# Tail scores in another bank, spread queries ahead of layer 0, a pause inside an expert's weight split, and six more filler matmuls, in a fused model on eight cores

## The chip, the cores and the metric

The kernel runs on all 8 cores of one Trainium2 chip. Each core works on 2 of 16 images and exchanges nothing with the others. The time is that of the slowest core, in device microseconds (us). Lower is better.

## The reference, cut to what matters

An image gives 16 patch tokens (layer norm over 3840 shifted pixels, then a projection to 192), and 128 text tokens follow, so a sequence has T = 144 tokens of width 192. Then come four residual steps, each on a layer norm of its input:

```python
...
h = h + _L0_attn_ref(_layernorm(h, axis=-1), ...)   # causal attention, 12 heads of 16
h = h + _L0_ffn_ref(_layernorm(h, axis=-1), ...)    # top-2 low-rank experts on q, k, v, then attention
h = h + _L1_attn_ref(_layernorm(h, axis=-1), ...)   # as the kernel uses it: two softmax maps over pairs of heads
h = h + _L1_ffn_ref(_layernorm(h, axis=-1), ...)    # 8 experts, top 2, SwiGLU of width 384, and one shared expert
...
```

The inputs are float32, and the last step's products are made in float32 accuracy from split operands (below).

## The kernel before, in words

A core holds its N = 288 tokens with the width on the partitions (C = 2 chunks of R = 96). Each engine has its own instruction stream, written out by hand, with semaphore waits between them. There is no planner: the order of the calls in each block is the order of the work.

**Front.** TensorE multiplies the patches while their weights (`wtok`) arrive, then projects layer 0's keys and queries, first the text tokens and then the image tokens (L1022 to L1047). ScalarE copies the text part of q (`qt_copied`, L421) and the image part (`q_ready`, L423). VectorE makes masked keys `kbd`, one half per head parity, and signals `kbd_ready` (L656), then `k` (L657).

**Layers 0 and 1**, the loop over `l` on every engine (L461, L781, L1188), are attention for b = 0 and 1. An image's first 128 query rows go in three groups g of four heads: `scores_a` (TensorE, L1114), `maxima_a` (VectorE, L715), `exp_a` (ScalarE, L434), `transposes_a` (TensorE, L1140), and a copy out by VectorE (`transposed_a`, L733) or ScalarE (`transposed`, L451). Its last 16 query rows, the tail, are handled for all heads together: `queries_b` (VectorE, L726) spreads the 16 queries over the heads into `qbd`, `scores_b` (L1130) multiplies, `maxima_b`, `exp_b` and `normalise_tail` (L744) follow, `transposes_b` (L1148) turns the result, then `values` (L1172) and the output projection (L1258). Each image owns four of the eight PSUM banks. `SCORE_BANKS`, `TRANSPOSE_BANK`, `TAIL_SCORES` and `TAIL_T` (L69 to L71) say which of the four holds what. Because the tail scores share bank 0 with the transposes of group 0, `scores_b` waits for their copy (`pt_dve`, L1132).

**Layer norm** in layers 1 and 2 (L661 and L1057): means on TensorE, nine small VectorE steps for the inverse root (`rsqrt`, L570), each waiting for the one before, and a transpose on TensorE that spreads it (L1053). In layer 1 a top-2 choice (`top2`, L677) and a low-rank product follow.

**Layer 2** ("mix") is done on VectorE and TensorE together, on 96 tokens at a time.

**Experts.** There are E1 = 9 experts of JE = 3 blocks. A weight is split in two parts, one rounded to fp32r and one the rest. GpSimd does this for experts 0 to 4 in the shadow of layers 0 and 1: `rounded(e)` (L380) is six casts, `rests(e)` (L359) is twelve subtractions. In front of expert 3 (`LATE_SPLIT`, L391) it waits for `adrep_ready`, which VectorE gives in layer 1 (L797). ScalarE and VectorE do experts 5 to 8 inside the last phase (L537, L915). SyncE loads expert e's weights into one of two buffers, from expert 2 on after `w_split` says that expert e - 2 is split (L335). In the last phase TensorE runs `hidden(j)`, ten matmuls of 288 columns, and `down(j)`, five, for 27 blocks j. For each block ScalarE takes the silu, VectorE multiplies by the up product (L904) and by the gate weight (L908), ScalarE rounds, VectorE takes the rest (L912).

**Fillers.** `keep_clock(n, bk)` (L961) issues n bf16 matmuls of 512 columns into a bank that nobody reads.

Of the kernel before, what the change touches and what calls it, by code (L numbers as in the profile page):

```python
# [22 lines left out]
ALU = mybir.AluOpType  # L23
# [5 lines left out]
T = TI + TT  # L29
HD = D // H  # L30
C, R = 2, 96
# [11 lines left out]
LATE_SPLIT = 3  # L43
# [26 lines left out]
TRANSPOSE_BANK = [0, 3, 1]  # L70
TAIL_SCORES, TAIL_T, SPREAD_T, VALUES = 0, 3, 0, 2  # L71
# [10 lines left out]
def program(nc, a, out):  # L82
    ctx = ExitStack()
    with ctx:
# [87 lines left out]
        def part(n_rows, first, pattern=None, **sizes):  # L172
# [70 lines left out]
        split_step, w_rounded, w_split, w_rounded_act = (  # L243
            sem(n) for n in ("split_step", "w_rounded", "w_split", "w_rounded_act"))
        gate_done, up_done, silu_done, up_used, hid_ready, hidhi_ready, hidlo_ready, down_done = (
            sem(n) for n in ("gate_done", "up_done", "silu_done", "up_used", "hid_ready", "hidhi_ready",
                             "hidlo_ready", "down_done"))
        b_half, out_ready, stored = sem("b_half"), sem("out_ready"), sem("stored")
# [67 lines left out]
        def _(sp):  # L316
# [9 lines left out]
            sp.dma_start(masks, a["masks"]).then_inc(ld_masks, 16)  # L326
            for l in range(3):
                for t, n in layer[l]:
                    if t.shape[0] == R + 1:
                        sp.dma_start(t[0:R], a[n][0:R]).then_inc(ld_l[l], 16)  # L330
                    else:
                        sp.dma_start(full(t), a[n]).then_inc(ld_l[l], 16)
                for t, n in biases[l]:
                    sp.dma_start(t[R:R + 1, 0], a[n][R:R + 1, 0]).then_inc(ld_l[l], 16)
            for e in range(E1):  # L335
                if e >= 2:
                    sp.wait_ge(w_split, e - 1)
                sp.dma_start(raw_a[:, e % 2], a["wgu_a"][:, e]).then_inc(ld_raw[e % 2], 16)
                sp.dma_start(raw_b[:, e % 2], a["wgu_b"][:, e]).then_inc(ld_raw[e % 2], 16)
                sp.dma_start(raw_d[:, e % 2], a["wdn"][:, e]).then_inc(ld_raw[e % 2], 16)  # L340
# [8 lines left out]
        def _(pool):  # L349
# [9 lines left out]
            def rests(e):  # L359
# [11 lines left out]
                pool.wait_ge(split_step, 2 * e + 1)  # L371
                for n in range(2):
# [16 lines left out]

            for e in range(SLOTS):  # L390
                if e == LATE_SPLIT:  # L391
                    pool.wait_ge(adrep_ready, 1)
                rounded(e)
                pool.wait_ge(w_rounded, e + 1)
                rests(e)
# [3 lines left out]
        def _(act):  # L399
# [61 lines left out]
            for l in range(2):  # L461
                if l == 1:
                    square(l)
                    gate(0)
                    act.wait_ge(q_done, 2)
# [63 lines left out]
            def rounded(j):  # L529
                act.wait_ge(hid_ready, j + 1)  # L530
# [28 lines left out]
        def _(dve):  # L559
# [80 lines left out]

            def masked_keys(part_of, src, m):
# [15 lines left out]
            cp(img_of_both(k), img_of_both(ps[0:R, 2:4, 0:N])).then_inc(k_ready, 1)  # L657
            nc.vector.memset(coef[:, 0:H], 1.0 - LAMBDA_INIT)
# [66 lines left out]

            def queries_b(b):  # L726

                for c in range(C):
                    ins = tt(qbd[:, b, c], q[:, c, b * T + 128:(b + 1) * T].unsqueeze(1).to_broadcast([R, HC, TB]),
                             head_q[:, :].unsqueeze(2).to_broadcast([R, HC, TB]), ALU.mult)  # L730
                ins.then_inc(qbd_ready[b], 1)
# [49 lines left out]
            for l in range(2):  # L781
# [112 lines left out]
            def hidden(j):  # L894
# [609 lines left out]
```

## Time and profile before

| | |
|---|---|
| median of 3 runs | 212.8 us (211.83 to 212.84) |
| the profiled execution's own time | 212.37 us |
| its span on the slowest core, core 5 | 210.6 us |
| spans of the eight cores | 205.4 to 210.6 us |
| TensorE, VectorE, ScalarE, GpSimd busy on core 5 | 195.7, 141.1, 72.1, 47.2 us |
| mean granted TensorE clock, core by core | 0.947 to 0.997 of full speed |

The span runs from the first to the last instruction of a core. A granted clock of 1.0 is 2.4 GHz and 0.5 is 1.2 GHz. TensorE's busy time contains the fillers, so it doesn't say how much of the time is useful. As the result is that of the slowest core, a stretch of half clock on one core counts in full, and a gain on the seven others counts for nothing until that core has gained too.

### The profile page before, as it was taken

The numbers are of one execution on the slowest core, as the hardware profiler recorded it, in microseconds if no ns is written. First come the engines' busy times: TensorE is split into PE (matmuls) and PEld (weight loads), VectorE is DVE, ScalarE is ACT, GpSimd is POOL, SyncE is SP. The second block draws the span as 40 slices with busy tenths as digits, with TensorE's granted clock in tenths as the row PEclk, the third lists the DMA queues.
The fourth block names the chain that finished last, engine by engine and source line by source line (L and its number), as shares of the span: only waits on it lengthen the run. The fifth ranks groups of instructions, "written<-read, shape, count | busy, mean of one in ns | idle before, by whom it ended". The sixth has DMA issues, their size and how long they took to land.

```text
span 210.6 us, 3767 instructions; the slowest of 8 cores (205.4 to 210.6 us)
## 1 busy us (share of the span) xinstructions
PE 195.7 (93%) x1409; PEld 154.9 (74%) x1409; DVE 141.1 (67%) x366; ACT 72.1 (34%) x237; POOL 47.2 (22%) x101
## 2 busy tenths in 40 slices
PE   7788999998999899789999998999999999999992
PEld 2454666676775565556767898875899999999991
DVE  0866534738445546885547999935686997898563
ACT  2211332664110025782104001012536663764330
POOL 4000008999940089960000000000000000000000
PEclk9999965558999999999999999999999999999998
DMA  5999993061432000605000000000000056000001
GB/s 144 277 321 247 220 298 136 5 205 26 184 118 87 0 3 0 205 17 193 0 0 3 0 0 3 0 0 3 0 0 3 10 199 205 3 0 0 3 0 42
DMA packets 7591, 16.64 MB, mean 79 GB/s; under 512 B 1524, under 2 KB 2740, under 8 KB 7574
## 3 DMA queue, kind: packets, MB, share of 16 engines
q1 hardware_dynamic: 7158, 16.22, 25.4%
q10 hardware_dynamic: 416, 0.20, 0.5%
q8 instruction: 11, 0.18, 0.3%
q14 instruction: 6, 0.05, 0.1%
HBM read 16.19 MB, written 0.22 MB: 78 GB/s over the span
## 4 chain that ended last, share of the span: by engine, by line
PE 65%; DVE 22%; DMA 6%; SPq 2%; issue 2%; ACT 1%; DVEq 0%; ACTq 0%
DMA work<-in_wtok 6%; PE ps L964 6%; PE ps L1123 4%; DVE work L292 4%; PE ps L1361 3%; PE ps L1365 3%; PE ps L1364 3%; PE ps L1108 3%; PE ps L1363 3%; DVE work L310 3%; PE ps L1362 3%; PE ps L1144 2%; PE ps L1183 2%; PE ps L1018 2%; PE ps L1258 2%; PE ps L1376 2%
## 5 line engine op out<-in xcount | busy, mean ns | idle before, releaser
L964 PE MATMUL ps<-filler 128*128 128x512 bf16 x95 | 26.1, 397 | 1.5 <-POOL ones_d L353 1.3
L440 ACT ACTIVATE work<-ps,nmax 128x128 f32<-128x128 f32 (+1 forms) x48 | 18.4, 526 | 16.5 <-DVE nmax L717 16.5
L527 ACT ACTIVATE work<-ps 128x288 f32<-128x288 f32 x27 | 11.0, 412 | 24.3 <-PE ps L1365 24.3
L964 PEld LDWEIGHTS ps<-filler 128*128 128x128 bf16 x95 | 9.2, 103 | 11.5 <-issue 3.7
L1361 PE MATMUL ps<-y_hi,wa_hi 128*128 128x288 f32 x54 | 16.6, 307 | 0.4 <-DVE work L900 0.4
L1365 PE MATMUL ps<-y_lo,wb 128*128 128x288 f32 x54 | 15.9, 295 | 0.0
L904 DVE TENSOR_TENSOR work<-work,ps 128x288 f32<-128x288 f32 x24 | 10.8, 452 | 7.6 <-PE ps L1365 7.3
L1364 PE MATMUL ps<-y_hi,wb 128*128 128x288 f32 x54 | 15.9, 294 | 0.0
L1363 PE MATMUL ps<-y_hi,wa_lo 128*128 128x288 f32 x54 | 15.9, 294 | 0.0
L1362 PE MATMUL ps<-y_lo,wa_hi 128*128 128x288 f32 x54 | 15.9, 294 | 0.0
L385 POOL CAST wa_hi<-raw_a 128x384 fp32r<-128x384 f32 x10 | 5.1, 509 | 44.5 <-DMA raw_d<-in_wdn 29.7
L912 DVE TENSOR_TENSOR hid_lo<-work,hid_hi 128x288 fp32r<-128x288 f32 x27 | 12.2, 452 | 0.4
L1284 PE MATMUL ps<-const,work 96*96 96x96 f32 x120 | 11.2, 250 | 1.2 <-DVE work L310 0.8
L1284 PEld LDWEIGHTS ps<-const,work 96*96 96x96 f32 x120 | 10.7, 165 | 2.1 <-DVE work L310 1.0
L533 ACT CAST hid_hi<-work 128x288 fp32r<-128x288 f32 x27 | 11.5, 427 | 1.5 <-DVE work L908 1.0
L717 DVE TENSOR_REDUCE nmax<-ps 128x4 f32<-128x512 f32 (+1 forms) x12 | 8.5, 718 | 5.2 <-PE ps L1126 4.1
L908 DVE TENSOR_TENSOR work<-work,ps 128x288 f32<-128x288 f32 x24 | 10.9, 454 | 1.4
L440 ACT ACTIVATION_READ_ACCUMULATOR work<-ps,nmax 128x1 f32 x48 | 11.7, 244 | 0.0
L1123 PE MATMUL ps<-work,q 32*128 32x256 f32 (+1 forms) x48 | 11.3, 557 | 0.4 <-ACT q L423 0.4
L365 POOL TENSOR_TENSOR wa_lo<-raw_a,wa_hi 128x192 fp32r<-128x192 f32 x20 | 11.6, 609 | 0.4
L374 POOL TENSOR_TENSOR wb<-raw_b,wb 64x192 fp32r<-64x192 f32 x20 | 11.3, 593 | 0.4
L1361 PEld LDWEIGHTS ps<-y_hi,wa_hi 128*128 128x128 f32 x54 | 10.1, 187 | 0.6 <-DVE work L900 0.6
(265 smaller groups left out, 467.4 us busy)
## 6 DMA issues: line engine op xcount, KB each, us to landing
raw_a<-in_wgu_a SPq DMA_DIRECT2D x9, 384.0 KB, 3.1
raw_b<-in_wgu_b SPq DMA_DIRECT2D x9, 384.0 KB, 3.8
work<-in_wtok SPq DMA_DIRECT2D x5, 576.0 KB, 10.2
raw_d<-in_wdn SPq DMA_DIRECT2D x9, 288.0 KB, 4.2
w_qkv<-in_w_qkv SPq DMA_DIRECT2D x3, 432.0 KB, 11.0
work<-in_tok_x SPq DMA_DIRECT2D x1, 480.0 KB, 3.3
w_out<-in_w_out SPq DMA_DIRECT2D x2, 144.0 KB, 10.7
lora_b<-in_lora_b SPq DMA_DIRECT2D x1, 288.0 KB
```

Source lines behind the costliest of these rows:

```text
L365: tt(wa_lo[:, s, n, f], raw_a[:, r, n, f], wa_hi[:, s, n, f].bitcast(F32), ALU.subtract)
L440: ins = fn(pa[:, b, hh // HC, 0:KEYS[l], hh % HC], src, ACT.Exp, bias=nmax[:, b, hh:hh + 1], accum_out=total[:, b, hh:hh + 1])
L533: copy(hid_hi[:, j % 4], u_hid[:, j % 4]).then_inc(hidhi_ready, 1)
L912: tt(hid_lo[:, j % 4], u_hid[:, j % 4], hid_hi[:, j % 4].bitcast(F32), ALU.subtract)\
L964: mm(ps[:, bk, :], full(filler), filler[:, :].unsqueeze(1).to_broadcast([128, 4, 128]), start=True, stop=True)
L1123: ins = mm(dst, q[r, c, b * T:b * T + 128], kbd[r, c, :, b * T:b * T + KEYS[l]], start=True, stop=l > 0)
L1284: ins = mm(ps[0:R, 2 * i + c, 0:TR], prod[i][:, b * D + c * R:b * D + (c + 1) * R], ident[0:TR, 0:TR], start=b == 0, stop=b == terms - 1)
L1361: mm(dst, wa_hi[:, s, n, cols], y_hi[:, 0], start=True, stop=False)
L1362: mm(dst, wa_hi[:, s, n, cols], y_lo[:, 0], start=False, stop=False)
L1363: mm(dst, wa_lo[:, s, n, cols], y_hi[:, 0], start=False, stop=False)
L1364: mm(dst, wb[:, s, n, cols], y_hi[:, 1], start=False, stop=False)
L1365: mm(dst, wb[:, s, n, cols], y_lo[:, 1], start=False, stop=True).then_inc(done, 1)
```

## The change

1. **Banks.** The tail scores go into bank 3, and the transposes of group 1 into bank 0. `scores_b` no longer waits for `pt_dve`; `transposes_a` of group 1 does. For image 1, `scores_b` is issued ahead of the transposes of group 1.
2. **Queries.** VectorE makes layer 0's `qbd` right behind `k_ready`, ahead of the layer loop. Layer 1's stay where they were.
3. **GpSimd and loads.** SyncE issues expert 0's loads ahead of layer 1's weights and expert 1's ahead of layer 2's. GpSimd's first cast waits for `kbd_ready`. The wait for `adrep_ready` moves from the front of expert 3 into expert 2 (`PAUSED`), ahead of its last four subtractions. Expert 3's casts move to ScalarE, four instructions in layer 1 behind `gate(0)` and ahead of the copy to `disp_s`.
4. **Fillers.** One more ahead of the image projections, one behind them, and two in `transposes_b` of layer 0 for each image.
5. **Experts' hidden product.** VectorE multiplies the silu by the gate weight first, which needs no up product, and by the up product second; `up_used` now also says that `u_hid` is ready.
6. **End.** The last matmul into bank 7 goes ahead of that into bank 6, and the first of the three closing additions waits for it alone (`b_done`).

```diff
-LATE_SPLIT = 3
+PAUSED = 2
...
 SCORE_BANKS = [0, 2, 1]
-TRANSPOSE_BANK = [0, 3, 1]
-TAIL_SCORES, TAIL_T, SPREAD_T, VALUES = 0, 3, 0, 2
+TRANSPOSE_BANK = [0, 0, 1]
+TAIL_SCORES, TAIL_T, SPREAD_T, VALUES = 3, 3, 0, 2
...
+            def raw_in(e):
+
+                sp.dma_start(raw_a[:, e % 2], a["wgu_a"][:, e]).then_inc(ld_raw[e % 2], 16)
+                sp.dma_start(raw_b[:, e % 2], a["wgu_b"][:, e]).then_inc(ld_raw[e % 2], 16)
+                sp.dma_start(raw_d[:, e % 2], a["wdn"][:, e]).then_inc(ld_raw[e % 2], 16)
+
             for l in range(3):
+                if l:
+                    raw_in(l - 1)
                 for t, n in layer[l]:
...
-            for e in range(E1):
-                if e >= 2:
-                    sp.wait_ge(w_split, e - 1)
...
+            for e in range(2, E1):
+                sp.wait_ge(w_split, e - 1)
+                raw_in(e)
...
                 pool.wait_ge(split_step, 2 * e + 1)
+                if e == PAUSED:
+                    pool.wait_ge(adrep_ready, 1)
                 for n in range(2):
...
+            pool.wait_ge(kbd_ready, 1)
             for e in range(SLOTS):
-                if e == LATE_SPLIT:
-                    pool.wait_ge(adrep_ready, 1)
-                rounded(e)
-                pool.wait_ge(w_rounded, e + 1)
+                if e == PAUSED + 1:
+                    pool.wait_ge(w_rounded_gate, 4)
+                else:
+                    rounded(e)
+                    pool.wait_ge(w_rounded, e + 1 if e <= PAUSED else e)
                 rests(e)
...
                     gate(0)
+                    e = PAUSED + 1
+                    act.wait_ge(ld_raw[e % 2], 48 * (e // 2 + 1))
+                    for dst, src in ((wa_hi[:, e], raw_a[:, e % 2]), (wb[:, e], raw_b[:, e % 2]),
+                                     (da_hi[:, e], raw_d[:, e % 2, :, 0:DA]),
+                                     (db[:, e, :, 0], raw_d[:, e % 2, :, DA:D])):
+                        copy(dst, src).then_inc(w_rounded_gate, 1)
                     act.wait_ge(q_done, 2)
...
             def rounded(j):
-                act.wait_ge(hid_ready, j + 1)
+                act.wait_ge(up_used, j + 1)
...
             cp(img_of_both(k), img_of_both(ps[0:R, 2:4, 0:N])).then_inc(k_ready, 1)
+            dve.wait_ge(qt_copied, 1)
+            for b in range(G):
+                queries_b(b)
...
-                dve.wait_ge(q_ready, l + 1)
-                for b in range(G):
-                    queries_b(b)
+                if l == 1:
+                    dve.wait_ge(q_ready, 2)
+                    for b in range(G):
+                        queries_b(b)
...
-                dve.wait_ge(up_done, j + 1)
-                if e == 0:
-                    tt(u_hid[:, i], s_hid[:, i], ps[:, up_bank, 0:N], ALU.mult).then_inc(up_used, 1)
-                    dve.wait_ge(up_used, j + 1)
-                    dve.sem_inc(hid_ready, 1)
-                else:
-                    tt(t_hid[:, i], s_hid[:, i], ps[:, up_bank, 0:N], ALU.mult).then_inc(up_used, 1)
+                if e:
                     if j % JE == 0:
                         dve.wait_ge(comb_done, e)
-                    dve.wait_ge(up_used, j + 1)
-                    tt(u_hid[:, i], t_hid[:, i], ps[:, 4 + e % 2, 0:N], ALU.mult).then_inc(hid_ready, 1)
+                    step(tt(t_hid[:, i], s_hid[:, i], ps[:, 4 + e % 2, 0:N], ALU.mult))
+                dve.wait_ge(up_done, j + 1)
+                tt(u_hid[:, i], (t_hid if e else s_hid)[:, i], ps[:, up_bank, 0:N], ALU.mult).then_inc(up_used, 1)
...
             rest(NJ - 1)
+            dve.wait_ge(b_done, 1)
+            tt(o_ab[0:DB, 1], ps[0:DB, 7, 0:N], h3[0:DB, 1], ALU.add).then_inc(b_half, 1)
             dve.wait_ge(down_done, NJ)
-            tt(o_ab[0:DB, 1], ps[0:DB, 7, 0:N], h3[0:DB, 1], ALU.add).then_inc(b_half, 1)
...
-            keep_clock(2, 5)
+            keep_clock(3, 5)
...
             project_part(0, 1, img_of).then_inc(q_done, 1)
+            keep_clock(1, 5)
...
             def scores_b(l, b):
                 pe.wait_ge(qbd_ready[b], l + 1)
-                pe.wait_ge(pt_dve[b], 2 * l + 1 if b == 0 else l + 1)
...
             def transposes_a(l, b, g):
                 pe.wait_ge(exp_done[b], NG * l + g + 1)
+                if g == 1:
+                    pe.wait_ge(pt_dve[b], 2 * l + 1 if b == 0 else l + 1)
...
+                if l == 0:
+                    keep_clock(2, bank(b, VALUES))
                 pe.wait_ge(lb_ready[b], l + 1)
...
                 scores_a(l, 1, 2)
+                scores_b(l, 1)
                 transposes_a(l, 1, 1)
-                scores_b(l, 1)
...
-                mm(ps[:, 6, 0:N], da_hi[:, s, jj, :], hid_lo[:, i], start=False, stop=last)
-                mm(ps[:, 7, 0:N], db[:, s, jj].rearrange("p m d -> p (m d)"), hid_lo[:, i], start=False, stop=last)\
-                    .then_inc(down_done, 1)
+                ins = mm(ps[:, 7, 0:N], db[:, s, jj].rearrange("p m d -> p (m d)"), hid_lo[:, i], start=False,
+                         stop=last)
+                if last:
+                    ins.then_inc(b_done, 1)
+                mm(ps[:, 6, 0:N], da_hi[:, s, jj, :], hid_lo[:, i], start=False, stop=last).then_inc(down_done, 1)
```

## Rows read from the trace of the kernel before

**Rows 1.** The page: span, and granted clock of core 5 in 40 slices.
```profile
span 210.6 us, 3767 instructions; the slowest of 8 cores (205.4 to 210.6 us)
...
PEclk9999965558999999999999999999999999999998
```

**Rows 2.** All cores: span and mean granted clock.
```profile
core 3: 207.1 us, clock 0.995
...
core 5: 210.6 us, clock 0.947
...
core 7: 205.4 us, clock 0.997
```

**Rows 3.** Page of core 2: granted clock in 40 slices.
```profile
PEclk9999999999995999799999999999999999999999
```

**Rows 4.** Output projections, first and last start: cores 7, 2 and 5 in turn.
```profile
L1258 PE MATMUL ps<-o,w_out x32: 286/286/342, 50.5 to 96.8; 96*96 96x144 f32 x32
L1258 PE MATMUL ps<-o,w_out x32: 286/286/343, 51.1 to 101.6; 96*96 96x144 f32 x32
L1258 PE MATMUL ps<-o,w_out x32: 286/286/343, 57.6 to 102.0; 96*96 96x144 f32 x32
```

**Rows 5.** Copy of layer 0's image queries, start: core 7, then core 1.
```profile
L423 ACT ACTIVATE q<-ps x1: 220/220/220, 27.1 to 27.1; 96x64 f32<-96x64 f32 x1
L423 ACT ACTIVATE q<-ps x1: 220/220/220, 29.3 to 29.3; 96x64 f32<-96x64 f32 x1
```

**Rows 6.** Core 7, VectorE in layer 0 in order of time: start, us, instruction.
```profile
32.77 1.67 DVE L729 TENSOR_TENSOR qbd<-q,const 96x96 f32<-96x96 f32 x4
34.36 1.27 DVE L717 TENSOR_REDUCE nmax<-ps 128x4 f32<-128x512 f32 x2
...
40.53 0.45 DVE L723 TENSOR_REDUCE nmax_b<-ps 96x2 f32<-96x288 f32 x1 [0.49 <-PE ps L1137]
```

**Rows 7.** Core 7, TensorE in layer 0: [idle before, released by].
```profile
36.38 0.46 PE L1135 MATMUL ps<-k,qbd 96*96 96x144 f32 x2 [0.92 <-DVE work L735]
...
40.91 0.81 PE L964 MATMUL ps<-filler 128*128 128x512 bf16 x3
...
42.85 0.51 PE L1159 MATMUL ps<-const,work 96*96 96x16 f32 x4 [0.51 <-DVE work L753]
```

**Rows 8.** Core 7, GpSimd: first casts of experts 0 and 1, expert 2's end.
```profile
31.87 0.50 POOL L385 CAST wa_hi<-raw_a 128x384 fp32r<-128x384 f32 x1 [29.02 <-DMA raw_d<-in_wdn]
...
41.26 0.50 POOL L385 CAST wa_hi<-raw_a 128x384 fp32r<-128x384 f32 x1 [0.17 <-POOL wb L374]
...
57.34 2.25 POOL L374 TENSOR_TENSOR wb<-raw_b,wb 64x192 fp32r<-64x192 f32 x4
```

**Rows 9.** Core 7, layer 1's inverse root: its first step, and TensorE behind it.
```profile
56.22 0.16 DVE L573 TENSOR_SCALAR var<-ps 96x3 f32<-96x3 f32 x1 [1.53 <-PE ps L1068]
...
59.85 0.45 PE L1053 MATMUL ps<-const,rs 96*96 96x96 f32 x3 [1.71 <-DVE rs L581]
```

**Rows 10.** Core 5, the same two instructions.
```profile
63.31 0.16 DVE L573 TENSOR_SCALAR var<-ps 96x3 f32<-96x3 f32 x1 [1.53 <-PE ps L1068]
...
65.07 0.44 PE L1053 MATMUL ps<-const,rs 96*96 96x96 f32 x3
```

**Rows 11.** Core 7, ScalarE in layer 1, and the longest cast of a weight.
```profile
67.75 0.40 ACT L467 COPY disp_s<-ps 128x288 f32<-128x288 f32 x1 [4.54 <-PE ps L1206]
...
L545 ACT CAST wa_hi<-raw_a x4: 835/836/837, 155.5 to 180.2; 128x768 fp32r<-128x768 f32 x4
```

**Rows 12.** Core 7, layer 1's tail scores of image 1 and what stood ahead.
```profile
84.68 0.81 PE L1144 MATMUL ps<-const,work 128*128 128x128 f32 x4
...
86.02 0.45 DVE L723 TENSOR_REDUCE nmax_b<-ps 96x2 f32<-96x288 f32 x1 [0.46 <-PE ps L1135]
```

**Rows 13.** Core 7, the last blocks and the closing additions.
```profile
200.39 0.40 PE L1376 MATMUL ps<-hid_lo,da_hi 128*128 128x288 f32 x1 [0.42 <-DVE hid_lo L912]
...
201.61 0.45 DVE L950 TENSOR_TENSOR work<-ps,work 64x288 f32<-64x288 f32 x1 [0.69 <-PE ps L1377]
```

More of the change, by code:

```diff
@@ L242, in program @@
             sem(n) for n in ("hi_ready", "lo_ready", "comb_ready", "comb_done"))
[L243 to L246, printed above, removed]
+        split_step, w_rounded, w_split, w_rounded_act, w_rounded_gate = (
+            sem(n) for n in ("split_step", "w_rounded", "w_split", "w_rounded_act", "w_rounded_gate"))
+        gate_done, up_done, silu_done, up_used, hidhi_ready, hidlo_ready, down_done = (
+            sem(n) for n in ("gate_done", "up_done", "silu_done", "up_used", "hidhi_ready",
                              "hidlo_ready", "down_done"))
-        b_half, out_ready, stored = sem("b_half"), sem("out_ready"), sem("stored")
+        b_done, b_half, out_ready, stored = sem("b_done"), sem("b_half"), sem("out_ready"), sem("stored")
         layer = [[(w_out[0], "w_out0"), (b_out, "b_out")],
@@ L334, in _ @@
                     sp.dma_start(t[R:R + 1, 0], a[n][R:R + 1, 0]).then_inc(ld_l[l], 16)
-            for e in range(E1):
-                if e >= 2:
-                    sp.wait_ge(w_split, e - 1)
-                sp.dma_start(raw_a[:, e % 2], a["wgu_a"][:, e]).then_inc(ld_raw[e % 2], 16)
-                sp.dma_start(raw_b[:, e % 2], a["wgu_b"][:, e]).then_inc(ld_raw[e % 2], 16)
-                sp.dma_start(raw_d[:, e % 2], a["wdn"][:, e]).then_inc(ld_raw[e % 2], 16)
+            for e in range(2, E1):
+                sp.wait_ge(w_split, e - 1)
+                raw_in(e)
             sp.wait_ge(out_ready, 1)
@@ L639, in _, with queries_b @@
             rsqrt(ps[0:NI, 7, G:G + 1], EPS, var[0:NI, 0:1], rs[0:NI, 0:1], rt[0:NI, 0:1]).then_inc(img_rs, 1)
+            def queries_b(b):
+                for c in range(C):
+                    ins = tt(qbd[:, b, c], q[:, c, b * T + 128:(b + 1) * T].unsqueeze(1).to_broadcast([R, HC, TB]),
+                             head_q[:, :].unsqueeze(2).to_broadcast([R, HC, TB]), ALU.mult)
+                ins.then_inc(qbd_ready[b], 1)
             def masked_keys(part_of, src, m):
@@ L724, in maxima_b @@
                     ALU.max, negate=True).then_inc(maxb_ready[b], 1)
[L726 to L731, printed above, removed]
             def transposed_a(l, b, g):
@@ L1375, in down @@
                 pe.wait_ge(hidlo_ready, j + 1)
-                mm(ps[:, 6, 0:N], da_hi[:, s, jj, :], hid_lo[:, i], start=False, stop=last)
-                mm(ps[:, 7, 0:N], db[:, s, jj].rearrange("p m d -> p (m d)"), hid_lo[:, i], start=False, stop=last)\
-                    .then_inc(down_done, 1)
+                ins = mm(ps[:, 7, 0:N], db[:, s, jj].rearrange("p m d -> p (m d)"), hid_lo[:, i], start=False,
[3 more added lines that the diff above has]
+                mm(ps[:, 6, 0:N], da_hi[:, s, jj, :], hid_lo[:, i], start=False, stop=last).then_inc(down_done, 1)
             def routed(e):
                 if e >= 3:
-                    pe.wait_ge(hid_ready, JE * (e - 1))
+                    pe.wait_ge(up_used, JE * (e - 1))
                 for i in range(NT):
```

## The prediction, written before the changed kernel was run

> **What bounds the kernel now.** I read the cores first, since the result is that of the slowest one. Core 5 took 210.6 us and core 7 only 205.4, with the same program; their mean granted clocks are 0.947 and 0.997 [rows 2]. In the page's slices core 5 stands at half clock, 1.2 GHz, from about 28 to 48 us, inside layer 0's attention [rows 1]. Then I looked for where the cores part. The output projections close layers 0 and 1, so their first and last starts are milestones [rows 4]. Core 5 reaches the first 7.1 us after core 7 (57.6 against 50.5). Core 2 loses nothing up to there, but takes 50.5 us between the two where core 7 takes 46.3: 4.2 us, and its slices show the half clock within that stretch [rows 3]. From the last projection on core 5 and core 7 run alike: 108.6 us of span are left on each. So two things make the result: the program at full clock, 205.4 us, and what the slowest core loses to the clock and to a late start.
>
> At full clock I then read core 7's stages in order of time. In layer 0 VectorE spreads the tail queries, 1.67 us, in front of image 1's two maxima, while ScalarE waits for these [rows 6], and TensorE waits 0.92 us for the copy out of bank 0 ahead of the tail scores [rows 7]. In layer 1's norm VectorE's inverse root takes 3.6 us from its first step to TensorE's transpose (56.22 to 59.85), and TensorE stands 1.71 us [rows 9]; GpSimd subtracts at the same time, until 59.6 [rows 8]. On core 5, which comes by after GpSimd has paused, the same steps take 1.8 us [rows 10]. The last phase is TensorE's own and hides VectorE, up to its last blocks [rows 13].
>
> **The change, part by part, at full clock (core 7).**
>
> Queries and banks, layer 0. The four products leave a place in front of image 1's maxima and stand at about 27.4 us, ahead of the first maxima. Taken out, they bring image 1's maxima forward by up to 1.6 us. Bounds: 0 and 1.67 us [rows 6]. I walk on: ScalarE's exponentials of image 1 start at about 33.6 instead of 35.1; with the wait of 0.92 us gone the tail scores of image 0 follow at once; but image 1's last scores need its first eight exponentials and the eight transposes ahead of them, so its last maxima end near 39.3, the tail scores near 39.5 and their maxima near 40.1, where they ended at 41.0. I take 0.9. The wait isn't gone but moved: group 1's transposes are late next if the copy is.
>
> What the moved products cost where they now stand. VectorE would otherwise wait for layer 0's first scores, six matmuls behind the copy of the queries at 27.1 [rows 5], so until about 28.5. At 0.42 us each (1.67 by 4 [rows 6], among GpSimd's casts), the products end near 29.0. The exponentials of group 1 depend on scores that come later (about 31.4), so up to about 0.5 us is covered: cost 0. If they cost 2.2 us, 0.1 to 0.5 us comes through.
>
> GpSimd. Its first cast waited until 31.87 for data [rows 8]; now the data come ahead of layer 1's weights, and it starts at `kbd_ready`, near 27.3. An expert takes 9.4 us (31.87 to 41.26). So experts 0 and 1 are split by 46.1, and expert 2 up to its pause by 53. The root at 55 us then runs alone: 3.63 - 1.76 = 1.9 us gained [rows 9, 10]. Bounds: 0 (a core that comes late has it already) and 1.9. TensorE's nine fillers there take about 2.1 us and the transpose comes behind them, so the root can't give more. On SyncE's queue three transfers now stand ahead of layer 1's eight and three ahead of layer 2's; the bytes are the same, all that feeds the first cast had landed by 31.87 before, and layer 1's weights have their first reader at 61: cost 0.
>
> Expert 3's casts, four on ScalarE: at most 4 x 0.84 = 3.4 us in an idle time of 4.54 us [rows 11]. Their data, asked for when expert 1 is split (46), are there by about 51. Queued behind them is the copy to `disp_s`, on which the whole low-rank product waits, so the cover is 1.1 us. Cost 0; if it fails, every microsecond comes through. After `adrep_ready` GpSimd has 2.2 us of expert 2 [rows 8], 6.5 of expert 3 (9.4 less six casts of some 0.5) and 9.4 of expert 4, 18 us, where it had 19: layer 1's attention meets the same neighbour as before. The last experts' loads on SyncE's queue, behind `w_split` 4 and 5, go out at much the same time: cost 0, covered by some 60 us.
>
> Layer 1's order. Image 1's tail scores go ahead of four transposes (0.81 us), so their maxima at 86.02 come up to 0.8 earlier [rows 12]. But VectorE, busy with the last group's maxima, stands only 0.46 us ahead of them, so 0.4. Bounds 0 and 0.46.
>
> Fillers. Three take 0.81 us [rows 7], 0.27 each. Two stand where TensorE waited 0.51 us for `lb` [rows 7]: even, cost 0. With the other two at about 27 us: 0.1 together. Bounds 0 and 1.6 (six of them with no cover).
>
> Last phase. Behind its first blocks TensorE waits nowhere but in the last ones, so the new order of the two products is hidden by the matmuls of two other blocks, and costs 0. In the last blocks TensorE waits 0.42 us for a rest behind both products [rows 13]; one of them goes ahead of the up product, which gives 0.3. The closing additions start one matmul earlier: 0.1. Sum 0.4, bounds 0 and 0.9 (both waits, 0.42 and one addition of 0.45).
>
> Sum for core 7: 205.4 - 0.9 - 1.9 - 0.4 - 0.4 + 0.1 = 201.9 us.
>
> **A rule to weigh.** Between VectorE and GpSimd the row shows: a root of nine tiny steps takes twice as long beside GpSimd [rows 9, 10]. The Trainium skill (SBUF — State Buffer, section "Who interferes with whom") says that an instruction of VectorE with both inputs in SBUF excludes one of GpSimd that reads SBUF, and that whichever starts first keeps the port for its whole length. By that rule the trace agrees, and it speaks against one half of this change: the moved products read two SBUF tiles and now start together with GpSimd's first casts.
>
> **From core 7 to the slowest core.** Core 3, hardly slowed (0.995), took 207.1: 1.7 us over core 7 for a late start [rows 2], and core 1 starts layer 0 even 2.2 later [rows 5]. I add 1.7: 203.6. What the clock still takes on the slowest core no row can tell: bounds 0 (cores 7 and 3) and 7.1 (core 5), or 11.3 if core 2's 4.2 comes on top. The change fills the waits of TensorE that stood ahead of these falls: four fillers in layer 0, one each at 25 and 27 us, just ahead of core 5's fall; the 1.71 us at the root, ahead of core 2's. I take 2.5, nearer to 0, since five of the eight cores had lost little. That gives 206.1 us of span. Around the span lie 212.37 - 210.6 = 1.8 us: 207.9. The profiled execution lies 0.4 under the median of the runs, so the forecast for the median is 208.3 us, 2.1% less.
>
> **Rivals.**
> (a) *One core still loses the whole stretch.* 201.9 + 7.1 + 1.8 = 210.8, with the late start 212.5. For it: three runs within 0.5% of each other, so some core is hit each time, and the fillers are few. Against: they stand where it begins.
> (b) *Slower: a core falls twice.* The fall of layer 0 (7.1) and that of layer 1 (4.2) on one core give 201.9 + 11.3 + 1.8 = 215.0. It decides from a loss of 9.1 us on. No core here shows both, and the change removes waits ahead of each.
> (c) *The early collision.* GpSimd's casts (0.50 us) and the moved products hold each other up, one cast per product, 4 x 0.50 on top of some 1 us of their own, so 1.5 us are late at the first maxima and 1 of them stays: 209.3. This is what the page's rule would make of it. For it: 0.42 us each among casts; against: they were slowed by less than a cast each.
> (d) *ScalarE's casts outrun their cover*, because expert 1 is split late or the top-2 steps are short: every microsecond past 1.1 delays layer 1; at 2 us late 210.3.
> (e) *It doesn't reach the slowest core*: a core with a fall in layer 0 passes the root alone anyway, and has only 0.9 + 0.4 + 0.4 less. 210.6 - 1.6 + 1.8 = 210.8, as (a).
>
> **How the numbers follow.** Forecast 0.62; (a) with (e) 0.20, a third of it within 0.5% of now; (b) 0.05; (c) 0.07; (d) 0.06. About 0.5% is what a measurement of this kernel can tell from no change: under 211.7 is faster. Faster 0.85, same 0.10, slower 0.05. Range: low 205.3 (203.6 + 1.8 with no loss at all, 205.4), high 211.5 (in the middle of (a), 210.8 to 212.5, so that at most 2 in 10 lie outside).
>
> **What would show it.** Right: on undisturbed cores the root takes 1.8 us, the first projection starts near 49.7 for a core that copies its queries at 27.1, and the second group of projections ends 44 us later; no half clock between 28 and 48 us on any core; the copy to `disp_s` still waits for TensorE; no wait of 0.42 us in the last blocks. Wrong: a granted clock of 0.5 through layer 0 on some core (a), the first maxima behind 29.5 us (c), ScalarE casting when the transposes for `disp_s` are done (d), or TensorE idle in the last phase.

## The result, and the profile after

The changed kernel takes 207.13 us, the median of four runs (206.61, 206.83, 207.44 and 212.22), where the kernel before took 212.82 beside it (211.83 to 213.52). The ratio is 0.974, with a 95% interval of 0.969 to 0.979. In some executions, with the change and without it, single cores lose much more to the clock (the longest spans, 216 us and more, stand in no profile); the ratios leave these out, the medians and the lists of times do not. A second measurement gave 206.42 against 214.09, ratio 0.964 (0.958 to 0.969). The forecast was 208.3, in a range of 205.3 to 211.5.

The page of the profiled execution (207.44 us) begins so; PEclk is the granted clock of its slowest core, core 0:

```profile
span 205.4 us, 3775 instructions; the slowest of 8 cores (202.6 to 205.4 us)
...
PEclk9999799999999999999999999999999999999998
```

Against [rows 1] the hole from 28 to 48 us is gone. What is left is one slice near 20 us. The view of the cores tells that this is now the exception:

```profile
core 0: 205.4 us, clock 0.989
...
core 3: 202.6 us, clock 0.998
...
core 7: 203.1 us, clock 1.000
```

The spread of 2.8 us lies in the front alone. Core 0 copies its queries 2.7 us after core 3, and then both run the same times. Here are core 3's copy and its output projections, in the form of [rows 4, 5], and after them core 0's copy:

```profile
L432 ACT ACTIVATE q<-ps x1: 220/220/220, 27.9 to 27.9; 96x64 f32<-96x64 f32 x1
L1277 PE MATMUL ps<-o,w_out x32: 286/286/342, 50.5 to 94.8; 96*96 96x144 f32 x32
```

```profile
L432 ACT ACTIVATE q<-ps x1: 221/221/221, 30.6 to 30.6; 96x64 f32<-96x64 f32 x1
```

From such rows of all eight cores I made this table of stages (us from one milestone to the next; the last two columns meet at the experts' first matmul and end at the second of the three closing additions):

| | copy of queries to first projection | first to last projection | to the experts | experts to the end |
|---|---|---|---|---|
| before, core 7 | 23.3 | 46.3 | 47.1 | 58.1 |
| before, all cores | 23.1 to 30.7 | 44.5 to 50.4 | 47.1 | 58.1 |
| after, all cores | 22.6 | 44.0 to 44.3 | 47.1 | 57.4 |

Against core 7 an undisturbed core gains 0.7 + 2.0 + 0.7 = 3.4 us. Core 7 is one of four that did not fall in layer 0; they took 23.1 to 23.7 us there, 23.4 on average. The disturbed ones gain what the half clock had taken: up to 8.1 us in layer 0 and up to 6.1 in layer 1's stretch.

Three stretches of core 3 in order of time (start, us, engine, instruction, idle time before and releaser). First layer 0:

```profile
28.06 1.67 DVE L659 TENSOR_TENSOR qbd<-q,const 96x96 f32<-96x96 f32 x4
28.07 0.60 POOL L392 CAST wa_hi<-raw_a 128x384 fp32r<-128x384 f32 x1 [25.22 <-DVE work L665]
...
30.03 0.68 DVE L742 TENSOR_REDUCE nmax<-ps 128x4 f32<-128x512 f32 x1
...
39.61 0.45 DVE L748 TENSOR_REDUCE nmax_b<-ps 96x2 f32<-96x288 f32 x1
...
40.12 2.26 POOL L370 TENSOR_TENSOR wa_lo<-raw_a,wa_hi 128x192 fp32r<-128x192 f32 x4
...
40.17 1.19 DVE L767 TENSOR_SCALAR pb<-pb,inv_b 96x144 f32<-96x144 f32 x2
41.50 0.99 DVE L771 TENSOR_TENSOR work<-pb,const 96x96 f32<-96x96 f32 x2
...
43.72 0.59 DVE L760 COPY work<-inv 128x192 f32<-128x192 f32 x1
...
44.27 2.26 POOL L381 TENSOR_TENSOR wb<-raw_b,wb 64x192 fp32r<-64x192 f32 x4
...
44.41 1.08 DVE L767 TENSOR_SCALAR pb<-pb,inv_b 96x144 f32<-96x144 f32 x2
45.64 1.00 DVE L771 TENSOR_TENSOR work<-pb,const 96x96 f32<-96x96 f32 x2
46.56 0.21 DVE L759 RECIPROCAL inv<-total 128x12 f32<-128x12 f32 x1
```

The moved products take 1.67 us for four beside GpSimd's first casts, as in [rows 6]. The first maxima start 2.1 us behind the copy; counted from core 7's copy at 27.1 that is 29.2, not behind the 29.5 of rival (c). The last tail maxima start 11.7 us behind the copy, where they stood 13.4 behind it [rows 5, 6]: 1.7 us came forward, and only 0.7 of it reached the projections. The last rows tell where to look for the rest: VectorE's small products stand beside GpSimd's subtractions now.

Then layer 1's root and the casts on ScalarE:

```profile
56.22 0.16 DVE L588 TENSOR_SCALAR var<-ps 96x3 f32<-96x3 f32 x1 [1.53 <-PE ps L1084]
...
57.98 0.44 PE L1069 MATMUL ps<-const,rs 96*96 96x96 f32 x3
...
61.24 0.81 ACT L479 CAST wa_hi<-raw_a 128x768 fp32r<-128x768 f32 x1
61.96 0.83 ACT L479 CAST wb<-raw_b 128x768 fp32r<-128x768 f32 x1
62.70 0.51 ACT L479 CAST da_hi<-raw_d 128x384 fp32r<-128x384 f32 x1
63.11 0.35 ACT L479 CAST db<-raw_d 128x192 fp32r<-128x192 f32 x1
65.88 0.40 ACT L482 COPY disp_s<-ps 128x288 f32<-128x288 f32 x1 [2.42 <-PE ps L1225]
```

The root takes 1.76 us, as alone on core 5 [rows 10], not 3.63 [rows 9], and the idle time of 1.71 us ahead of TensorE's transpose is gone. The casts end at 63.46, and ScalarE still waits 2.42 us for TensorE.

Last, the end:

```profile
197.78 0.40 PE L1395 MATMUL ps<-hid_lo,db 128*128 128x288 f32 x1
...
198.88 0.45 DVE L964 TENSOR_TENSOR work<-ps,work 64x288 f32<-64x288 f32 x1 [0.57 <-PE ps L1395]
199.25 0.44 DVE L966 TENSOR_TENSOR work<-ps,work 128x288 f32<-128x288 f32 x1
```

TensorE's wait of 0.42 us for the rest [rows 13] is gone.

### The profile page after: what moved, and what is told of

It is laid out like the page before. It is cut to its first block, busy times and chain, and to the rows that moved or that the text cites. A ratio compares the mean times of both kernels' runs of the same rounds, so it can differ in the third digit from the quotient of the medians.

```text
span 205.4 us, 3775 instructions; the slowest of 8 cores (202.6 to 205.4 us)
## 1 busy us (share of the span) xinstructions
PE 190.8 (93%) x1415; PEld 150.5 (73%) x1415; DVE 141.8 (69%) x366; ACT 73.6 (36%) x241; POOL 45.0 (22%) x95
## 3 DMA queue, kind: packets, MB, share of 16 engines
q1 hardware_dynamic: 7158, 16.22, 27.1%
## 4 chain that ended last, share of the span: by engine, by line
PE 61%; DVE 24%; DMA 7%; ACT 3%; SPq 3%; issue 2%; DVEq 0%; ACTq 0%
DMA work<-in_wtok 7%; PE ps L979 6%; DVE work L292 4%; PE ps L1380 3%; DVE work L310 3%; PE ps L1384 3%; PE ps L1383 3%; PE ps L1382 3%; PE ps L1381 3%; PE ps L1139 3%; PE ps L1202 2%; PE ps L1033 2%; PE ps L1124 2%; PE ps L1277 2%; PE ps L1105 2%; PE ps L1395 2%
## 5 line engine op out<-in xcount | busy, mean ns | idle before, releaser
L979 PE MATMUL ps<-filler 128*128 128x512 bf16 x101 | 29.6, 416 | 1.9 <-POOL ones_d L358 1.3
L979 PEld LDWEIGHTS ps<-filler 128*128 128x128 bf16 x101 | 10.1, 106 | 13.3 <-issue 5.7
L542 ACT ACTIVATE work<-ps 128x288 f32<-128x288 f32 x27 | 11.0, 412 | 24.3 <-PE ps L1384 24.3
L920 DVE TENSOR_TENSOR work<-work,ps 128x288 f32<-128x288 f32 x24 | 10.9, 453 | 8.1 <-ACT work L542 7.2
L922 DVE TENSOR_TENSOR work<-work,ps 128x288 f32<-128x288 f32 x27 | 12.2, 453 | 1.0 <-DVE work L920 0.2
L1380 PEld LDWEIGHTS ps<-y_hi,wa_hi 128*128 128x128 f32 x54 | 10.1, 187 | 0.6 <-DVE work L922 0.6
L392 POOL CAST wa_hi<-raw_a 128x384 fp32r<-128x384 f32 x8 | 4.2, 522 | 28.5 <-DVE work L665 27.9
L1381 PEld LDWEIGHTS ps<-y_lo,wa_hi 128*128 128x128 f32 x54 | 10.2, 188 | 0.0
```

The source lines that it names most:

```text
L922: tt(u_hid[:, i], (t_hid if e else s_hid)[:, i], ps[:, up_bank, 0:N], ALU.mult).then_inc(up_used, 1)
L979: mm(ps[:, bk, :], full(filler), filler[:, :].unsqueeze(1).to_broadcast([128, 4, 128]), start=True, stop=True)
L1380: mm(dst, wa_hi[:, s, n, cols], y_hi[:, 0], start=True, stop=False)
L1381: mm(dst, wa_hi[:, s, n, cols], y_lo[:, 0], start=False, stop=False)
```

## The experiments

Twelve kernels ran, in three groups, each group beside the kernel before on the same chip (214.09, 213.4 and 213.59 us). Diffs against the changed kernel have `-` for what it has.

**The same kernel again.**

> The changed kernel once more, as the measure for the others of this call. Expected: 206.5 to 208 us, an undisturbed core near 202.6 to 203.2 us of span, 22.6 us from the copy of layer 0's image queries to the first output projection, 44.3 us from the first to the last output projection, 57.4 us from the first expert matmul to the closing addition. At most one short stretch of half clock on one core in eight.

206.42 us, ratio 0.964 (0.958 to 0.969). Every core takes 22.6, 44.2 to 44.3, 47.0 to 47.1 and 57.3 to 57.4 us. Core 6 stands at half clock from 15.7 to 22.5 us and copies its queries at 31.4: again only the front parts the cores.

**Without the six fillers.**

```diff
-            keep_clock(3, 5)
+            keep_clock(2, 5)
             pe.wait_ge(y_ready, 2)
...
             project_part(0, 1, img_of).then_inc(q_done, 1)
-            keep_clock(1, 5)
...
-                if l == 0:
-                    keep_clock(2, bank(b, VALUES))
                 pe.wait_ge(lb_ready[b], l + 1)
```

> The changed kernel without its six new fillers. Theory A (the fillers hold the clock): half clock comes back inside layer 0 on one or more of eight cores, the slowest core loses 2 to 7 us, 209 to 213 us in all. Theory B (the clock is held because TensorE's waits ahead of the falls have gone, with the early queries, the free bank and the root without GpSimd): no half clock in layers 0 and 1, the time within 0.5 us of the changed kernel, or 0.1 less for the fillers left out.

210.93 us, the median of six (206.59 to 211.87). In five of them the slowest core took 208.4 to 209.9 us with a mean clock of 0.951 to 0.959; in the sixth no core was under 0.987. No ratio is given; by the medians it is 210.93 against 214.09. The mean clocks of the executions without a profile point the same way. The three profiled cores that stood at half clock through layer 0 have a mean of 0.947 to 0.959. Of the 456 readings of a core in kernels without the fillers 66 lie between 0.93 and 0.96, in 41 of 57 executions; of the 528 with them, in 66 executions, none does. Here are the page's clock of the slowest core, core 1, and the same two stretches of it, then of core 3 of the changed kernel. Columns of a stretch: its length, busy time of PE, PEld, DVE, ACT and POOL with counts, granted clock, DMA share, GB/s:

```profile
PEclk9999975559999999999999999999999999999999
```

```profile
25.00:28.50 3.50, 3.22 (x25) 2.27 (x23) 2.53 (x14) 0.81 (x2) 0.06 (x1) 1.00 1.06 220
29.10:46.20 17.10, 17.10 (x66) 11.52 (x64) 7.95 (x21) 8.83 (x45) 16.62 (x34) 0.50 0.59 160
```

```profile
25.00:28.50 3.50, 3.36 (x26) 2.34 (x26) 2.43 (x12) 0.81 (x2) 0.43 (x1) 1.00 1.03 242
29.10:46.20 17.10, 16.68 (x130) 11.82 (x128) 14.31 (x37) 12.08 (x60) 16.61 (x35) 1.00 0.55 141
```

In 17.1 us the core at half clock issues 66 matmuls where the other issues 130. Once fallen, it did not rise before 46 us. Its layer 0 took 28.8 us. Five other cores (0 and 2 to 5) fell for 3.4 us at 44.7 to 46.7, just where the two fillers of each image are gone, and took 23.0 to 23.1. Cores 6 and 7 did not fall and took 22.6, as with fillers. So the fillers cost nothing in layer 0, and they hold the clock there, as theory A has it.

**The fillers alone**, put into the kernel before.

```diff
+            keep_clock(1, 5)
...
+                if l == 0:
+                    keep_clock(2, bank(b, VALUES))
                 pe.wait_ge(lb_ready[b], l + 1)
```

(and `keep_clock(3, 5)` for `keep_clock(2, 5)`.)

> The kernel before with the six new fillers and nothing else. Theory A: no half clock inside layer 0 on any core, but still at about 62 us (layer 1's root) on some; slowest core 208 to 209 us of span, 2 us under the kernel before. Theory B: falls as before, in layer 0 too, 212 to 213 us. Both: an undisturbed core keeps 46.3 us between first and last output projection.

213.26 us, ratio 0.998 (0.994 to 1.002): nothing. Yet no core stood at half clock in layer 0 (22.7 to 23.8 us, 23.4 on average). The loss moved: cores 0 and 7 fell at 63 us for 6.8 us and core 2 at 64 for 3.4. Theory A has the clock right and the time wrong: the slowest core took 211.3 us, not 208 to 209. Core 0's stretches:

```profile
60.00:63.00 3.00, 1.31 (x7) 0.58 (x7) 2.36 (x5) 0.00 (x0) 1.60 (x3) 1.00 0.00 0
63.00:70.00 7.00, 6.88 (x23) 5.10 (x24) 3.53 (x14) 0.22 (x1) 0.00 (x0) 0.53 0.48 157
```

In the root's stretch TensorE is busy 1.31 of 3 us. A core that loses layer 0 comes by later, after GpSimd has paused, and finds the root short [rows 10]; a core kept in time by the fillers meets GpSimd there.

**GpSimd's old order and loads**, all else changed.

```diff
-            pool.wait_ge(kbd_ready, 1)
             for e in range(SLOTS):
-                if e == PAUSED + 1:
-                    pool.wait_ge(w_rounded_gate, 4)
-                else:
-                    rounded(e)
+                if e == 3:
+                    pool.wait_ge(adrep_ready, 1)
+                rounded(e)
```

(with it go the pause inside `rests`, ScalarE's four casts and the early `raw_in(0)` and `raw_in(1)`.)

> The changed kernel with GpSimd's old order (no wait for kbd_ready, the pause ahead of expert 3, expert 3 rounded by GpSimd) and the old order of the loads. Both theories: the root beside GpSimd takes 3.6 us again, 46.2 us between the output projections on an undisturbed core (plus 1.9), layer 0 as in the changed kernel (22.6 us). Theory B: half clock at about 60 us comes back on one or two of eight cores, so the slowest loses 2 to 4 us more; 209 to 213 us. Theory A: no half clock there, 209 us.

211.15 us, ratio 0.985 (0.978 to 0.992). Seven of eight cores fell between 60.7 and 63.4 us, for 3.4 to 10.2 us, and took 48.1 to 51.0 us between the projections. Core 7 did not and took 46.3, as before. Page and stretch of core 1, and then its transpose behind the root:

```profile
PEclk9999999999995999999999999999999999999999
```

```profile
55.00:61.60 6.60, 4.54 (x31) 2.51 (x30) 4.57 (x13) 0.24 (x1) 4.89 (x10) 1.00 0.10 19
61.60:68.40 6.80, 6.80 (x23) 4.99 (x24) 3.30 (x14) 0.22 (x1) 0.00 (x0) 0.50 0.38 147
```

```profile
60.03 0.45 PE L1058 MATMUL ps<-const,rs 96*96 96x96 f32 x3 [1.93 <-DVE rs L585]
```

The same stretch of the changed kernel's core 3 (53.0 to 59.6 us, the fall's place counted back from the root) has TensorE busy for 6.30 of 6.6 us, and GpSimd for 0.42:

```profile
53.00:59.60 6.60, 6.30 (x42) 3.55 (x40) 3.91 (x19) 0.78 (x2) 0.42 (x1) 1.00 0.00 0
```

The run also showed what I had not expected: layer 0 took only 21.4 to 21.7 us on five cores (22.0 to 22.3 on three) where the changed kernel takes 22.6. Core 7 there, VectorE and GpSimd:

```profile
39.50 0.45 DVE L737 TENSOR_REDUCE nmax_b<-ps 96x2 f32<-96x288 f32 x1
...
39.82 2.27 POOL L378 TENSOR_TENSOR wb<-raw_b,wb 64x192 fp32r<-64x192 f32 x4
...
40.06 1.00 DVE L756 TENSOR_SCALAR pb<-pb,inv_b 96x144 f32<-96x144 f32 x2
...
43.43 0.34 DVE L749 COPY work<-inv 128x192 f32<-128x192 f32 x1
...
43.61 0.53 POOL L390 CAST wb<-raw_b 128x384 fp32r<-128x384 f32 x1
...
43.88 0.80 DVE L756 TENSOR_SCALAR pb<-pb,inv_b 96x144 f32<-96x144 f32 x2
44.82 0.84 DVE L760 TENSOR_TENSOR work<-pb,const 96x96 f32<-96x96 f32 x2
45.59 0.21 DVE L748 RECIPROCAL inv<-total 128x12 f32<-128x12 f32 x1
```

Both cores start the last tail maxima 11.7 us behind their copy of the queries (27.9 and 27.8). At image 0 GpSimd subtracts in both, and the scaling takes 1.00 us here against 1.19. At image 1 GpSimd, started at `kbd_ready`, subtracts; started by its data, it casts. There the copy, the scaling and the products take 0.34, 0.80 and 0.84 us here against 0.59, 1.08 and 1.00. The `inv` behind them comes 17.8 us behind the copy of the queries here and 18.7 in the changed kernel. So the early start costs about 1.0 us in layer 0 on five cores, and 0.3 to 0.6 on the three others.

**GpSimd's new order alone**, in the kernel before: the same part of the change with its loads and ScalarE's casts, the rest as before.

```diff
+            pool.wait_ge(kbd_ready, 1)
             for e in range(SLOTS):
-                if e == LATE_SPLIT:
-                    pool.wait_ge(adrep_ready, 1)
-                rounded(e)
+                if e == PAUSED + 1:
+                    pool.wait_ge(w_rounded_gate, 4)
+                else:
+                    rounded(e)
```

> The kernel before with GpSimd's new order, the new order of the loads and expert 3's casts on ScalarE, and nothing else. If the falls at about 62 us come from TensorE's wait at the root beside GpSimd, they are gone on all eight cores, and those inside layer 0 stay or grow, since no filler was added; 210 to 212 us. If they have another cause, they stay. Layer 0 of an undisturbed core: my prediction has GpSimd's early start at cost 0 (23.2 us, as before); by the run without GpSimd's new order it costs about 0.9 us (24.0 to 24.3 us). Between the output projections 44.4 us.

213.02 us, ratio 0.987 (0.981 to 0.993), but by the medians nothing (213.02 against 213.4). No core fell near 62 us, and all took 44.4 to 44.5 us between the projections; but core 2 stood at half clock through layer 0, which took 29.4 us. In six of the ten executions the slowest core took 209.9 to 212.8 us with a mean clock of 0.947 to 0.958, and in two more 218.0 and 219.6. Core 2's stretches:

```profile
28.50:45.50 17.00, 17.00 (x66) 11.52 (x64) 8.03 (x20) 8.68 (x45) 16.52 (x35) 0.50 0.53 155
60.00:70.00 10.00, 9.87 (x62) 6.47 (x62) 5.86 (x27) 3.12 (x7) 0.00 (x0) 1.00 0.00 0
```

Undisturbed cores took 23.5 to 23.6 us in layer 0, less than the 24.0 to 24.3 expected and 0.1 more than the average of the kernel before.

**Layer 0's queries back in their place.**

```diff
-            dve.wait_ge(qt_copied, 1)
-            for b in range(G):
-                queries_b(b)
...
-                if l == 1:
-                    dve.wait_ge(q_ready, 2)
-                    for b in range(G):
-                        queries_b(b)
+                dve.wait_ge(q_ready, l + 1)
+                for b in range(G):
+                    queries_b(b)
```

> The changed kernel with layer 0's spread queries back in front of image 1's maxima. Prediction: the move gives about two thirds of layer 0's 1.6 us, so an undisturbed core needs 23.4 to 23.9 us from the copy of the queries to the output projection instead of 22.6. Rival: the products cost as much ahead of the first maxima beside GpSimd's casts as they did later; then 22.6 to 22.8. No change elsewhere (44.3, 57.4).

207.3 us, ratio 0.974 (0.965 to 0.982). Layer 0 takes 22.5 to 22.6 us, the rest is unchanged: with the new banks the move is worth nothing.

**Banks and order of the tail scores back.**

```diff
-TRANSPOSE_BANK = [0, 0, 1]
-TAIL_SCORES, TAIL_T, SPREAD_T, VALUES = 3, 3, 0, 2
+TRANSPOSE_BANK = [0, 3, 1]
+TAIL_SCORES, TAIL_T, SPREAD_T, VALUES = 0, 3, 0, 2
...
-                scores_b(l, 1)
                 transposes_a(l, 1, 1)
+                scores_b(l, 1)
```

(with the wait for `pt_dve` back in `scores_b`.)

> The changed kernel with the tail scores back in bank 0 behind the copy of group 0, and image 1's tail scores behind the transposes of group 1. Prediction: layer 0 gives back 0.3 to 0.6 us (22.9 to 23.2), layer 1 0.4 (44.7). Rival, after reading the trace of the changed kernel: layer 1 got 0.55 us at the tail's maxima and lost 0.4 of it again beside GpSimd's subtractions, so 44.4.

208.31 us, ratio 0.971 (0.961 to 0.982). Layer 0 takes 22.6 us on every core: with the early queries the banks are worth nothing there either. Layer 1's stretch takes 44.5 us, 0.1 to 0.2 more. Cores 0, 1 and 6 fell for 3.4 us at 79.9 to 84.4 and took 45.2. With both old, and GpSimd's new order, layer 0 takes 23.5 us (GpSimd's new order alone): either one gives the whole 0.9, so the two are substitutes.

**The old order of the two products in the experts.**

```diff
-                    step(tt(t_hid[:, i], s_hid[:, i], ps[:, 4 + e % 2, 0:N], ALU.mult))
-                dve.wait_ge(up_done, j + 1)
-                tt(u_hid[:, i], (t_hid if e else s_hid)[:, i], ps[:, up_bank, 0:N], ALU.mult).then_inc(up_used, 1)
+                    tt(t_hid[:, i], s_hid[:, i], ps[:, up_bank, 0:N], ALU.mult).then_inc(up_used, 1)
+                    dve.wait_ge(up_used, j + 1)
+                    tt(u_hid[:, i], t_hid[:, i], ps[:, 4 + e % 2, 0:N], ALU.mult).then_inc(hid_ready, 1)
```

(expert 0 again waits for its own product and raises `hid_ready` with an instruction of its own; the closing additions stay new.)

> The changed kernel with the old order of VectorE's two products in the last phase; the closing additions keep their new order. Expected: of the 0.7 us that the last phase gained, 0.3 at the third block comes from the wait that expert 0's blocks no longer have and 0.3 from the last blocks, so 58.0 us from the first expert matmul to the closing addition against 57.4. Rival: the last blocks' 0.4 come from the additions alone; then 57.7.

208.16 us, ratio 0.979 (0.972 to 0.986). The last phase takes 57.9 to 58.0 us. So of the 0.7 us gained there some 0.55 come from the products and 0.13 from the closing additions.

**GpSimd later.** It waits for the values of layer 0 and pauses ahead of expert 2's first subtraction:

```diff
-            pool.wait_ge(kbd_ready, 1)
+            pool.wait_ge(v_ready, 1)
...
-                if e == PAUSED:
-                    pool.wait_ge(adrep_ready, 1)
...
                     pool.wait_ge(w_rounded, e + 1 if e <= PAUSED else e)
+                if e == PAUSED:
+                    pool.wait_ge(adrep_ready, 1)
```

> The changed kernel with GpSimd's first cast behind layer 0's first value copy (about 31.5 us) instead of behind the masked keys (about 28), and its pause behind expert 2's casts instead of ahead of its last four subtractions. If layer 0's missing microsecond is the phase of GpSimd's subtractions against the tail's normalising steps, an undisturbed core needs 21.6 to 21.9 us in layer 0 instead of 22.6, keeps 44.3 (up to 44.8, since more of expert 2 now lies in layer 1's attention) between the output projections, and the time falls by 0.5 to 1. If it isn't the phase but the amount of GpSimd's work, 22.6 stays.

207.33 us, ratio 0.968 (0.963 to 0.972). Core 3:

```profile
L432 ACT ACTIVATE q<-ps x1: 219/219/219, 27.2 to 27.2; 96x64 f32<-96x64 f32 x1
L1277 PE MATMUL ps<-o,w_out x32: 286/286/343, 48.7 to 94.2; 96*96 96x144 f32 x32
```

Layer 0 takes 21.5 to 21.6 us, 1.1 less, and the next stretch 45.5, 1.2 more (45.7 on core 7). The work put off meets layer 1's attention; nothing is won.

**Layer 1's queries earlier**, ahead of image 1's values.

```diff
                 maxima_a(l, 0, 1)
+                if l == 1:
+                    dve.wait_ge(q_ready, 2)
+                    for b in range(G):
+                        queries_b(b)
                 values_out(l, 1)
-                if l == 1:
-                    dve.wait_ge(q_ready, 2)
-                    for b in range(G):
-                        queries_b(b)
```

> The changed kernel with layer 1's spread queries ahead of image 1's values, in VectorE's wait of 1.4 us for them, instead of in front of image 1's maxima. By the idle time 0.7 to 1.1 us less between the output projections (43.3 to 43.6 instead of 44.3). By what layer 0 showed, where neither the queries nor the banks alone were worth anything, 0 to 0.3 (44.0 to 44.3).

207.0 us, ratio 0.969 (0.966 to 0.972). Seven cores take 44.2 to 44.3 us as before, core 2 takes 43.3. No gain.

**Fillers in the front**, three behind the text's spread transposes.

```diff
                     ins.then_inc(txt_spread, 1)
+                    keep_clock(3, 5)
```

> The changed kernel with three more fillers in the front, ahead of TensorE's wait for the last piece of the patch weights. If the stretches of half clock between 12 and 23 us that are left on about one core in eight come from that wait, they are gone, and the slowest core, which is mostly one of those, gains 1 to 2 us (205 us). On cores whose weights come early the fillers cost up to 0.6 us. If they come from the waits ahead of it, they stay and the time is the same or 0.3 more.

207.09 us, ratio 0.969 (0.966 to 0.973). In the profile no core fell between 15 and 23 us, one did at 10.1; the copies of the queries start at 28.0 to 30.1 us, no earlier than in the changed kernel (27.9 to 30.6). That is inconclusive on the clock and no gain in time.

**All three together.**

> All three edits of this call at once. If they add up: layer 0 21.7, between the output projections 43.6, 204 us in all. If the phases of GpSimd decide, one of the stages is as in the changed kernel and the time 205.5.

206.57 us, ratio 0.970 (0.965 to 0.975), which the changed kernel's 0.964 (0.958 to 0.969) overlaps. Six cores take 21.5 + 44.4 to 44.5 us, 0.9 less than 22.6 + 44.3, and core 6 takes 21.6 + 43.5; but core 2 fell at 88.8 us for 10.2 and took 48.9. No version clearly beats the changed kernel.

## Why the prediction was right or wrong

**What bounds the kernel.** Right: the full-clock program and, on top, what the slowest core loses. The count over the profiles settles the second half. Eleven profiled kernels have the fillers, the changed one and its repetition among them: none of their 88 cores fell between 25 and 50 us. Of the 24 cores without them (the kernel before, no fillers, GpSimd alone) 11 did. Eleven profiled kernels have GpSimd's new order: none of their 88 cores fell between 60 and 70 us. Of the 24 with the old order 12 did. So there are two places where a core falls, with two separate remedies. Each alone leaves the slowest core nearly where it was (medians 213.26 against 214.09 and 213.02 against 213.4), since the other place still catches some core. With both the time is 0.964 to 0.979 of the kernel before in every version. No version had these two and nothing else; the other parts give about 1.5 of the 5.7 and 7.7 us by which the median fell in the two measurements. The prediction had both remedies, in one sentence each, but priced the loss as one term. That each is worth almost nothing without the other is what it did not say.

**Queries and banks.** Taken 0.9, measured 0.7 against core 7 before. By the experiments it is 0.9 beside GpSimd's new order (23.5 to 22.6 us), and beside its old one 1.6 (23.4 on average to 21.8). That is near the upper bound of 1.67 that the prediction gave. So it is luck that 0.7 lies near 0.9, and that the first projection came 22.6 us behind the copy, just as forecast (49.7 for 27.1): the gain was sized too low and GpSimd's cost left out. The step treated the two as links of one chain; they are substitutes, either alone is enough.

**GpSimd.** "Cost 0" in layer 0 was the step that failed. I asked when the casts would start, and not which of VectorE's instructions would then stand beside the subtractions. With the new attention order the early start costs 1.0 us (22.6 against 21.4 to 21.7 on five cores, and 21.5 when GpSimd starts later), with the old one 0.1 (23.5 against 23.4 on average). The root itself, 1.9, came as forecast: 1.76 us beside 3.63 [rows 9].

**ScalarE's casts.** At most 3.4 us in 4.54, taken as free: the four stand from 61.24 to 63.46, and 2.42 us of waiting are left. Rival (d) is out.

**Layer 1's order.** Taken 0.4, measured 0.1 to 0.2. The maxima did come forward, but the products behind them stand beside GpSimd. Core 3, with the new order:

```profile
83.58 0.44 DVE L748 TENSOR_REDUCE nmax_b<-ps 96x2 f32<-96x288 f32 x1
...
83.70 2.29 POOL L381 TENSOR_TENSOR wb<-raw_b,wb 64x192 fp32r<-64x192 f32 x4
...
85.10 1.00 DVE L771 TENSOR_TENSOR work<-pb,const 96x96 f32<-96x96 f32 x2
...
88.67 0.42 DVE L771 TENSOR_TENSOR work<-pb,const 96x96 f32<-96x96 f32 x2
```

The maxima start 16.68 us behind the copy to `adrep` (66.90), where it was 17.23 before (68.79, and 86.02 in [rows 12]): 0.55 earlier. The two products for `lb` take 1.00 us; the kernel before took 0.59 for them. The other image's pair at 88.67, when GpSimd has ended (85.99), takes 0.42.

**Last phase.** Taken 0.4, measured 0.7. I had costed expert 0's own wait and semaphore at nothing. The trace puts 0.26 us of the gain between the third and the fourth block, where expert 0's dropped wait lies, and 0.42 at the end. The last blocks and the additions, taken at 0.3 and 0.1, measured 0.3 and 0.13.

**Fillers.** Taken 0.1, measured 0: 22.6 us with and without on a core that does not fall.

The stages sum to 3.4 us where 3.5 was forecast; that the sum fits so well owes something to errors of both signs (0.2 and 0.3 too much, 0.3 and 0.1 too little).

**From core 7 to the slowest core.** I added 1.7 for a late start and 2.5 for the clock. The profiled execution has 3.5 for both (205.4 against 201.9), all of it in the front: core 0 copied its queries at 30.6, which is 3.5 behind 27.1. So the loss left is a late start and not one of attention; core 0 had stood at half clock from 20.0 to 23.4 us. The 1.7 was misread too: core 3 before copies its queries at 28.4, so only 1.3 of it was a late start. The median of 207.13 lies 1.2 us under the forecast: 0.7 was taken too much here, 2.0 us lie around the span where 1.8 were taken, and the median lies 0.3 under the profiled time, where I had added 0.4.

**The rivals.** (a) and (e), the whole stretch lost, is what happens without the fillers, by the mean clocks in five executions of six; the one profiled shows it in layer 0. (b) is not shown: no core of any profile fell both in layer 0 and at the root. The second falls at 86 to 87 us, on cores 2 and 6 before and on core 0 with the fillers alone, followed one at 62 to 63. (c) did not happen at the start: four products took 1.67 us, not the 3 that one cast per product would give. The Trainium skill (SBUF — State Buffer, section "Who interferes with whom") has the port kept for a whole instruction; these rows agree with the direction alone: the pair for `lb` takes 0.42 us alone, 0.84 beside casts and 1.00 beside subtractions, but the four moved products did not wait for a cast each. The collision that did cost something came twelve microseconds later, beside the subtractions.

**What stays open.** Why a core comes late in the front (its copy of the queries starts at 26.9 to 31.9 us over all profiles) was not settled: fillers there moved neither the time nor, for sure, the clock. Whether the falls in layer 0 are held off by the filler ahead of `y_ready`, by the one behind the queries or by the four ahead of `lb` was not told apart; the short falls at 45 to 47 us point to the last for those alone. And that GpSimd's subtractions, rather than its mere presence, cost the 1.0 us is argued from the durations of a few rows; no run changed only their kind.

## What to carry to other kernels

When all eight cores run the same program and the slowest sets the time, read every core's granted clock by stretch before pricing anything: a core can fall at several places, and closing one shows up only when the others are closed too. So test parts of such a change together and apart before dropping one that is "worth nothing". And when an engine's work is moved to free one place, list what it will stand beside at the new one; putting GpSimd off by one phase moved 1.1 us from one layer to the next and won nothing.

## What was unexpected in the hardware

A core that falls at about 29 us stays at half clock for 17.0 to 20.5 us although its TensorE is then busy all the time (17.10 of 17.10 us), and layer 0 takes 28.8 to 30.7 us for 22.6 to 23.5. Falls elsewhere last 3.4, 6.8 or 10.2 us. A wait at the root does not decide alone. Of the 24 cores with GpSimd's old order 20 had TensorE stand 1.70 to 1.95 us behind the root; twelve of these fell and eight did not, core 7 before [rows 9] among them. The four that stood 1.20 us or less did not fall. Six fillers of 0.27 us each, which cost layer 0 nothing, decided the median by 4.5 us (210.93 against 206.42).
